# Weights turned as float32 and taken by Sign on ScalarE, tiles of 2 heads by 8 batches, and a new order of the stages, in a gated attention and FFN kernel

**Profiler page.** The page is one execution under the profiler, slowest core; times in us unless marked ns, Lnnn a source line. Parts: engine busy times, 40 slices in busy tenths (PEclk is TensorE's granted clock), DMA queues, the critical chain, the costliest instruction groups (busy, mean ns, idle before and its releaser), DMA issues.

```text
span 782.8 us, 15173 instructions
## 1 busy us (share of the span) xinstructions
PE 703.8 (90%) x4678; PEld 510.4 (65%) x4678; DVE 660.1 (84%) x1556; ACT 535.1 (68%) x916; POOL 581.0 (74%) x537
## 2 busy tenths in 40 slices
PE   0257568999999999999999999999999999999985
PEld 0247566677777777777777767777777677775442
DVE  0469879999998989898999999998989898999761
ACT  5445416586777786868787776777777868766882
POOL 0697576898879788878787878888787878773550
PEclk9958879999999999999999999999999999999998
DMA  7736614352534434253534342423344243331101
GB/s 283 206 113 207 220 45 117 75 141 53 126 85 117 100 96 121 71 130 70 131 71 129 73 128 68 128 77 119 95 105 110 74 130 74 75 80 43 28 16 39
DMA packets 39774, 81.55 MB, mean 104 GB/s; under 512 B 2128, under 2 KB 2128, under 8 KB 39088
## 3 DMA queue, kind: packets, MB, share of 16 engines
q1 hardware_dynamic: 39728, 80.98, 39.1%
HBM read 72.42 MB, written 8.55 MB: 103 GB/s over the span
## 4 chain that ended last, share of the span: by engine, by line
PE 79%; DVE 8%; DMA 8%; SPq 2%; issue 2%; ACT 1%; DVEq 0%; ACTq 0%
PE y_ps L469 30%; PE d_ps L430 14%; PE u_ps L445 13%; PE g_ps L445 13%; DMA toep<-kernel_rows 5%; PE t_ps L420 4%; PE t_ps L378 3%; DMA ctx_rows<-in_ctx_dram 2%; DVE oT L816 2%; PE t_ps L401 2%; DVE prod L782 1%; PE t_ps L410 1%; DVE h L732 1%; ACT hT L574 1%; DVE prod L797 1%
## 5 line engine op out<-in xcount | busy, mean ns | idle before, releaser
L469 PE MATMUL y_ps<-kv_hi,toep 128*128 128x288 f32 x1280 | 295.4, 311 | 17.0 <-DVE prod L805 9.3
L469 PEld LDWEIGHTS y_ps<-kv_hi,toep 128*128 128x128 f32 x1280 | 218.0, 193 | 24.8 <-issue 19.6
L1068 POOL TENSOR_TENSOR h<-h,wln 128x512 f32<-128x512 f32 x128 | 164.4, 1287 | 87.0 <-ACT sq_junk L627 87.0
L469 PE MATMUL y_ps<-kv_lo,toep 128*128 128x288 f32 x640 | 192.2, 300 | 0.0
L1092 POOL TENSOR_TENSOR kv_lo<-kv,kv_hi 128x1152 fp32r<-128x1152 f32 x64 | 170.9, 2670 | 3.8 <-ACT kv_hi L645 3.8
L816 DVE TENSOR_REDUCE oT<-prod 128x256 f32<-128x2048 f32 x64 | 146.0, 2282 | 0.1
L445 PE MATMUL g_ps<-wg,xT 128*128 128x512 f16 x512 | 131.8, 380 | 1.3 <-ACT h L637 1.3
L445 PE MATMUL u_ps<-wu,xT 128*128 128x512 f16 x512 | 131.9, 380 | 0.3
L469 PEld LDWEIGHTS y_ps<-kv_lo,toep 128*128 128x128 f32 x640 | 123.7, 193 | 1.1
L430 PE MATMUL d_ps<-wd,hT 128*128 128x512 f16 x512 | 122.4, 383 | 2.2 <-ACT hT L574 2.2
L637 ACT ACTIVATE h<-g_ps,g_scale 128x512 f32<-128x512 f32 x128 | 88.0, 687 | 53.1 <-PE g_ps L445 53.0
(11 more groups left out here) (120 smaller groups left out, 988.7 us busy)
## 6 DMA issues: line engine op xcount, KB each, us to landing
toep<-kernel_rows SPq DMA_DIRECT2D x64, 512.0 KB, 5.7
q_rows<-in_x_dram SPq DMA_DIRECT2D x32, 256.0 KB
ctx_rows<-in_ctx_dram SPq DMA_DIRECT2D x32, 256.0 KB
res_rows<-in_x_dram SPq DMA_DIRECT2D x32, 256.0 KB
out_dram<-out_rows SPq DMA_DIRECT2D x32, 256.0 KB
h<-in_L_ffn_w_up_dram SPq DMA_DIRECT2D x3, 1024.0 KB, 18.0
h<-in_L_ffn_w_down_dram SPq DMA_DIRECT2D x3, 1024.0 KB, 8.6
wu<-in_L_ffn_w_gate_dram SPq DMA_DIRECT2D x2, 1024.0 KB, 6.6
```

The source lines that it names most:

```text
L469: last = nc.tensor.matmul(dst, r[:, part, (NB - 1 - d) * P:(NB - d) * P], data[:, c:c + w], start=(d == 0 and m == 0), stop=(d == k and m ...
L1068: nc.gpsimd.tensor_tensor(part, part, wln[:, c * L:(c + 1) * L], ALU.mult).then_inc(b_done, 1)
```

**Timings so far.**

| | before |
|---|---|
| median of 3 runs | 784.38 us (783.3 to 785.27) |
| profiled execution, its time | 784.63 us |
| profiled execution, its span | 782.8 us, 15173 instructions |
| TensorE matmul busy | 703.8 us (90%) |
| VectorE busy | 660.1 us (84%) |
| GpSimd busy | 581.0 us (74%) |
| ScalarE busy | 535.1 us (68%) |
| mean granted TensorE clock | 0.97 |
| DMA | 81.55 MB, 104 GB/s over the span |

**Reference program.**

```python
# x, ctx: (16 batches, 256 rows, 512); 32 heads of 8 rows
def xattn(k, v, q, ssm_kernel, D):            # k = v = ctx, q = layernorm(x)
    kv = einsum('bhil,bhjl->bijhl', k_, v_)   # 36 different pairs of the 64
    y = causal convolution of kv along l with ssm_kernel[h]   (by FFT)
    out = einsum('bijhl,bhil->bjhl', y + kv * D, q_)
def bit_linear(x, w):                         # x to 8 bits by row, w to -1, 0, 1 times mean|w|
    s = 1 / clip(mean(abs(w)), 1e-5)
    qw = clip(round(w * s), -1, 1) / s
    return einsum('bsh,oh->bso', activation_quant(x), qw)
def ffn(x, w_gate, w_up, w_down, ln_weight):  # 512 -> 2048 -> 512
    h = silu(bit_linear(x, w_gate)) * bit_linear(x, w_up)
    return bit_linear(rms_norm(h, ln_weight), w_down)
x = x + tanh(g_xattn) * xattn(ctx, ctx, layernorm(x), ssm_kernel, D)
x = x + tanh(g_ffn) * ffn(layernorm(x), w_gate, w_up, w_down, ln_weight)
```

**Change tried.** A tile now holds 2 heads of all 8 batches of a group instead of 4 heads of 4 batches, so one tile's convolution, turning in and turning back depend on two heads alone; kT, qT and oT become one buffer for each tile. Of the weights, VectorE (for gate and up) or GpSimd (for down) rounds a piece in one pass; TensorE turns the rounded float32 rows themselves, four 128x128 blocks at a time, 48 times; ScalarE takes each bank with Sign and a bias of minus the large number, which gives -1, 0 or 1. The narrowing on VectorE and its taking of the weights are gone. The down weight's last two pieces are first loaded for their sums where the gate weight's pieces lay, and loaded a second time into FFN rows for the rounding. All engines get a new order of their stage, and there is one more stage at the start (-3). Lines with a plus or a blank in the lists of a stage are the new order in full.

```diff
-GH, GB, TB = 4, 8, 4
+GH, GB, TH = 4, 8, 2
 GROUPS = (H // GH) * (B // GB)
-TILES = GB // TB
-GROWS = GH * HD
+TILES = GH // TH
+GROWS, TROWS = GH * HD, TH * HD
...
-FIRST, FIRST_FULL, LAST_FULL, LAST = -2, 7, GROUPS - 1 - 1, GROUPS - 1 + 5
+FIRST, FIRST_FULL, LAST_FULL, LAST = -3, 7, GROUPS - 1 - 1, GROUPS - 1 + 5
...
-BANK_USES = [("x0", 3), ("q1", 1), ("b1", 3), ("h0b", 4), ("h0a", 4), ("k0", 0), ("x1", 3), ("k1", 0),
-             ("b0", 2), ("h1b", 4), ("h1a", 4), ("q0", 0)]
+BANK_USES = [("k1", 1), ("b0", 3), ("h1a", 5), ("h1b", 5), ("q0", 1), ("b1", 3), ("x0", 3), ("q1", 1),
+             ("h0a", 4), ("h0b", 4), ("k0", 0), ("x1", 3)]
...
-        kT = [sb(f"kT{i}", [P, LB * GH * EXT]) for i in range(2)]
-        qT = [sb(f"qT{i}", [P, LB * GH * EXT]) for i in range(2)]
+        kT = [sb(f"kT{i}", [P, LB * TH * EXT]) for i in range(2 * TILES)]
+        qT = [sb(f"qT{i}", [P, LB * TH * EXT]) for i in range(2 * TILES)]
...
-        late = [x1_both[:].rearrange("p a b c -> p (a b c)"), h[0][:], h[1][:], h[2][:]]
-        w_buf = [[w[:].rearrange("p a b -> p (a b)").bitcast(F32)[:, i * I:(i + 1) * I] for w in (wu, wd) for i in range(2)],
-                 late, late]
+        early = [w[:].rearrange("p a b -> p (a b)").bitcast(F32)[:, i * I:(i + 1) * I] for w in (wu, wd) for i in range(2)]
+        late = [rows[:] for rows in h]
+        w_buf = [early, late, late[2:] + early[2:]]
+        again = late[2:]
...
+        def summed_chunk(w, k):
+
+            return (k + 2) % 4 if w == 2 else k
+
+        def order(w, c, part):
+            return 16 * w + 4 * c + part
+
+        def rounded_rows(w, c):
+            return again[c - 2] if w == 2 and c >= 2 else w_buf[w][c]
+
+        def weight_bank(w, part):
+            return (g_ps, u_ps)[part % 2] if w < 2 else d_ps
+
+        def weight_home(w, c, part):
+            if w < 2:
+                return (wg, wu)[w][:, part:part + 1, c * L:(c + 1) * L]
+            return wd[:, 4 * part:4 * part + 4, c * P:(c + 1) * P]
+
...
-            b0 = GB * s.par(lag) + TB * t
-            return bass.AP(tensor=d.tensor, offset=s.quad(lag) * (GROWS * L) + b0 * ROWS * L,
-                           ap=[[ROWS * L, TB], [L, GROWS], [1, L]])
+            rows = GB * s.par(lag) * ROWS + TROWS * t
+            return bass.AP(tensor=d.tensor, offset=s.quad(lag) * (GROWS * L) + rows * L,
+                           ap=[[ROWS * L, GB], [L, TROWS], [1, L]])
...
-                    sp.wait_ge(w_turned, 2 * (4 * (w - 1) + c) + 2)
+                    sp.wait_ge(w_turned, (12, 16, 28, 32)[k])
...
+            def reload_weight(w, c):
+
+
+                sp.wait_ge(w_turned, 36 + 4 * (c - 2))
+                sp.dma_start(again[c - 2], A["w_down"].rearrange("(c p) n -> c p n", p=P)[c]).then_inc(w_in[w][c], 16)
+
...
+                store(s, 5, 0); load_ctx(s, 0, 0); load_residual(s, 2, 1); load_q(s, 0, 1); load_ctx(s, 0, 1)
                 if s.num == 0:
+                    load_weight(1, 0)
+                if s.num == -3:
+                    load_gates()
+                if s.num == 0:
+                    load_weight(1, 1); load_weight(1, 2); store_kernel(); load_weight(1, 3)
+                if s.num == 2:
+                    load_weight(2, 2); load_weight(2, 3)
+                load_toep(s, 1, 0); load_toep(s, 1, 1)
+                if s.num == 1:
                     load_weight(2, 0)
                 if s.num == -2:
+                    load_kernel()
+                store(s, 5, 1)
+                if s.num == 2:
+                    load_ln()
+                if s.num == 1:
                     load_weight(2, 1)
+                load_q(s, -1, 0)
                 if s.num == -1:
+                    load_weight(0, 0)
+                load_toep(s, 1, 2); load_residual(s, 1, 0); load_toep(s, 1, 3)
+                if s.num == 2:
+                    reload_weight(2, 2)
                 if s.num == -1:
+                    load_weight(0, 1); load_weight(0, 2); load_weight(0, 3)
+                if s.num == 2:
+                    reload_weight(2, 3)
...
-            def turn_weight(w, c):
-
-
-                pe.wait_ge(w_narrowed, 4 * w + c + 1)
-                narrow = w_buf[w][c].bitcast(BF16)
-                for half in range(2):
-
-                    wait(pe, w_taken, 2 * (4 * w + c) + half - 1)
-                    bank_w = (g_ps, u_ps)[half][:].bitcast(BF16)
-                    for q in range(8):
-
-                        at = (q % 4) * L + (2 * half + q // 4) * P if w < 2 else (8 * half + q) * P
-                        at += at // (I // 2) * (I // 2)
-                        last = nc.tensor.transpose(bank_w[:, q * P:(q + 1) * P], narrow[:, at:at + P], ident_bf)
-                    last.then_inc(w_turned, 1)
+            def turn_weight(w, c, part):
+
+
+                pe.wait_ge(w_rounded[w], c + 1)
+
+                wait(pe, w_taken, order(w, c, part) - (1 if w < 2 else 0))
+                rows = rounded_rows(w, c)
+                for q in range(4):
+                    at = q * L + part * P if w < 2 else (4 * part + q) * P
+                    last = nc.tensor.transpose(weight_bank(w, part)[:, q * P:(q + 1) * P], rows[:, at:at + P], ident[:])
+                last.then_inc(w_turned, 1)
 
...
-                    wait(pe, red_done, s.count(GH, lag, GH))
+                    pe.wait_ge(red_done, s.count(GH, lag, TH * (t + 1)))
...
-                        pe.wait_ge(w_taken, 24)
+                        pe.wait_ge(w_taken, 32)
...
+                if s.num == 4:
+                    turn_weight(2, 3, 3)
+                turn_k(s, 1, 1); gate(s, 4, 4)
+                if s.num == 2:
+                    turn_weight(1, 0, 0)
+                down(s, 5, 0, 1); up(s, 4, 4)
+                if s.num == 2:
+                    turn_weight(1, 0, 1)
+                gate(s, 4, 5)
+                if s.num == 2:
+                    turn_weight(1, 0, 2); turn_weight(1, 0, 3)
+                turn_back(s, 3, 0); conv(s, 2, 2); turn_h(s, 5, 1, 0); up(s, 4, 5); conv(s, 2, 3); turn_h(s, 5, 1, 1)
+                down(s, 5, 1, 0); gate(s, 4, 6)
+                if s.num == 2:
+                    turn_weight(1, 1, 0); turn_weight(1, 1, 1)
+                turn_q(s, 1, 0)
+                if s.num == 2:
+                    turn_weight(1, 1, 2)
+                down(s, 5, 1, 1)
+                if s.num == 2:
+                    turn_weight(1, 1, 3); turn_weight(1, 2, 0); turn_weight(1, 2, 1); turn_weight(1, 2, 2); turn_weight(1, 2, 3); turn_weight(1, 3, 0); turn_weight(1, 3, 1)
+                if s.num == 3:
+                    turn_weight(2, 0, 0)
+                if s.num == 2:
+                    turn_weight(1, 3, 2); turn_weight(1, 3, 3)
+                if s.num == 3:
+                    turn_weight(2, 0, 1)
                 turn_back(s, 3, 1)
+                if s.num == 3:
+                    turn_weight(2, 0, 2); turn_weight(2, 0, 3); turn_weight(2, 1, 0)
+                conv(s, 2, 4); up(s, 4, 6)
+                if s.num == 3:
+                    turn_weight(2, 1, 1); turn_weight(2, 1, 2); turn_weight(2, 1, 3)
+                conv(s, 2, 5)
+                if s.num == 1:
+                    turn_weight(0, 0, 0); turn_weight(0, 0, 1); turn_weight(0, 0, 2); turn_weight(0, 0, 3)
+                if s.num == 3:
+                    turn_weight(2, 2, 0)
+                turn_x(s, 3, 0); gate(s, 4, 7); up(s, 4, 7)
+                if s.num == 1:
+                    turn_weight(0, 1, 0); turn_weight(0, 1, 1)
+                if s.num == 3:
+                    turn_weight(2, 2, 1)
+                turn_q(s, 1, 1); gate(s, 3, 0)
+                if s.num == 1:
+                    turn_weight(0, 1, 2); turn_weight(0, 1, 3)
+                if s.num == 3:
+                    turn_weight(2, 2, 2)
+                if s.num == 1:
+                    turn_weight(0, 2, 0); turn_weight(0, 2, 1)
+                conv(s, 2, 6)
+                if s.num == 3:
+                    turn_weight(2, 2, 3)
+                up(s, 3, 0); conv(s, 2, 7); turn_h(s, 4, 0, 0)
+                if s.num == 1:
+                    turn_weight(0, 2, 2); turn_weight(0, 2, 3)
+                if s.num == 3:
+                    turn_weight(2, 3, 0)
+                gate(s, 3, 1); up(s, 3, 1)
+                if s.num == 1:
+                    turn_weight(0, 3, 0); turn_weight(0, 3, 1)
+                if s.num == 3:
+                    turn_weight(2, 3, 1)
+                turn_h(s, 4, 0, 1); gate(s, 3, 2); down(s, 4, 0, 0); turn_k(s, 0, 0)
+                if s.num == 1:
+                    turn_weight(0, 3, 2); turn_weight(0, 3, 3)
+                if s.num == 3:
+                    turn_weight(2, 3, 2)
+                conv(s, 1, 0); up(s, 3, 2); turn_x(s, 3, 1)
                 if s.num == 1:
                     total(1)
+                gate(s, 3, 3)
+                if s.num == 2:
+                    total(2)
                 if s.num == 0:
                     total(0)
```

(75 more changed lines are left out.)

**After the run.** The kernel now needs 1.2% less time.

The changed kernel takes 775.68 us (median of 4 runs, 773.18 to 777.12) against 784.83 us of the kernel before beside it: a ratio of 0.9877 (95% interval 0.9839 to 0.9915), some 9 us less. The span went from 782.8 to 772.8 us. TensorE's busy time rose from 703.8 to 708.2 us; its idle time fell from 79.0 to 64.6 us, and 12.9 of those 14.4 us lie in the first 160 us.

A forecast was written before the change was run, and what follows sets the result against it. TensorE's matrix work was taken to bound the middle, leaving all gain to the start: about 26 us less VectorE work and earlier rows, less what stays hidden, give 16 us; 784 - 16 = 768 us, range 753 to 791.

The forecast's parts named there:

- the changed tiles were taken as the same work: Whole kernel: same products and as many elements in every turned tile, so nothing expected from the middle; no size for tiles.
- VectorE's relief: Start, VectorE: 47 us of narrowing and takes go, about 21 us of roundings come back; about 26 us less work.
- The term that was named without a size: Start, TensorE: 192 turnings in float32, longer than in bfloat16, stand against the gain; no size given.
- most of ScalarE's takes hide: Start, ScalarE: 48 evictions of 0.69 us, 33 us, mostly hidden, as it is busy for only 30.0 of 80 us.
- The earlier loads: Start: 4 MB instead of 5 MB load ahead of the context, for which TensorE idled 17.8 us; no separate gain given.
- The middle: From 200 to 700 us: TensorE is busy for all 500 us, its work stays, so no difference is expected.
- the rival that put 1.5 us into each group: Middle: new order makes TensorE wait 1.5 us in each of 16 groups, 24 us, ending at 792 us; slower 0.23.

**Why the prediction was right in its range and wrong in its cause.**

- **The main cause.** The kernel got faster because a tile's rows lie in 8 blocks of DRAM instead of 4, and a row transfer then keeps about twice as many DMA engines busy. Two runs show it from two sides. With the new tiles alone, in the old order with the old weights and with every wait for four heads as before, the kernel took 770.69 us (ratio 0.983, 0.9795 to 0.9865). With the old tiles, weights and order, but each row transfer cut into four, it took 768.55 us (ratio 0.9803, 0.9768 to 0.9838). In the last store, where nothing but rows moves, the kernel before moved some 100 GB/s and the one with the new tiles some 190 GB/s; the store is awaited for 3.4 us instead of 5.3 us (3.3 us in the changed kernel).
- **Where the time was.** The Toeplitz rows, which are loaded behind the tiles' rows, were on the chain of work that ended last: in the first 170 us it held three of their transfers of 13.1 to 13.6 us, and with the new tiles alone it holds none. There the first convolution starts at 47.7 us instead of 54.5 us and the first gate product at 116.7 us instead of 126.6 us. Over the whole span TensorE's idle time fell from 79.0 to 69.1 us and its busy time from 703.8 to 698.9 us; from 40 to 120 us its granted clock was 0.83 instead of 0.75.
- **How the profile and the skill are read together here.** The Trainium skill says, on the page "DMA: Bandwidth & Descriptors", section "Why a DMA increments its semaphore by 16 and not by 1", that a transfer runs on the largest number of engines, up to 16, that divides the slowest dimension of both access patterns. By that page 4 blocks give 4 engines, 8 blocks 8, and one batch's 32 rows 16. The trace agrees for the first two: where the rate stands flat, 0.26 of the engines are busy before (35 to 42 us, 98 GB/s) and 0.53 with the new tiles alone (33 to 37 us, 197 GB/s). For one batch's rows no stretch stands flat; there the last store is awaited for 1.3 us.
- **The step that failed: the changed tiles were taken as the same work.** The prediction said that the change leaves the products and the turned elements as they are, and so gave the tiles no term. That is true of TensorE's work, but not of the transfers. Those had their rows in the profile before: the three Toeplitz transfers, 40 us of its chain up to 170 us.
- **The step that failed: VectorE's relief as the gain.** The prediction put the first gate product 16 us earlier by about 26 us less work on VectorE and the earlier rows. In the changed kernel it starts 6.4 us earlier, at 120.2 us. With the weights' new way alone (rounded on GpSimd, turned as float32, taken by ScalarE) VectorE was busy for 29.4 us from 40 to 120 us instead of 65.7 us, and yet the first gate product started 3.8 us later than before, at 130.4 us, and the kernel took 786.32 us (ratio 1.0018, 1.0003 to 1.0034).
- **The term that was named without a size: the float32 turnings.** They are busy for 31.8 us in the changed kernel, against 17.8 us of the bfloat16 ones. Of these 14.0 us only 4.4 us show in TensorE's whole busy time: its matmuls overlap in the trace, and the other products were shorter by some 3 us, added up by line. How much of that the higher granted clock gave (0.91 instead of 0.75 from 40 to 120 us) is not shown.
- **That most of ScalarE's takes hide: only about half.** In the changed kernel the 48 takes, which move the turned blocks out of PSUM, are 32 us of ScalarE's time (33 predicted), and TensorE waits 15.1 us for them; before, it waited 10.3 us for VectorE's. With the weights' new way alone it waited 15.0 us. VectorE's takes were no better in the new order: placed there, sixteen in a row for the gate and for the up weight, with the clip from below left out, the changed kernel took 816.78 us; other places were not run.
- **The earlier loads: half shown.** The first context turning starts at 21.7 us instead of 28.8 us. But with the new tiles and the weights' new way in the old order it starts at 26.6 us and the first gate product at 119.6 us, against 120.2 us in the changed kernel, so the earlier rows do not show there. With 5 MB ahead of the context instead of 4 the changed kernel waited for it until 23.7 us and took 778.31 us, a ratio (0.9874 to 0.9943) that its own (0.9839 to 0.9915) overlaps.
- **The middle: right.** TensorE is busy for 499.99 of the 500 us from 200 us on, so the new order made no wait there, and the rival that put 1.5 us into each group did not come.
- **The sum.** The transfers gave some 15 us (784.6 to 769.9 us with the tiles alone). The weights' new way took some 2 to 4 us of that back: 1.7 us with the old tiles, 3.7 us with the new ones (773.62 us), where the intervals just touch. The new order adds nothing that can be told from zero. This is worked out from the parts; the changed kernel with its transfers as before was not run. The measured 775.68 us lies in the predicted range of 753 to 791 us, but by luck: the gain of some 9 us, where 16 us were predicted, came from a part that had no term, and the part that had one gave none. The kernel before with each row transfer cut into four is, at 768.55 us, some 7 us faster than the changed kernel.

**What to carry to other kernels.**

When a change alters how rows are dealt to tiles, read the access pattern of the transfers as well as the compute work: count the outermost blocks, and look in the DMA view for plateaus at a fixed share of the engines (here 2 tenths at 98 GB/s). A kernel whose middle is full on TensorE, as this one, can still gain at both ends from shorter transfers. When several parts are changed at once, run each part alone, also the one that looks neutral.

**What the runs showed of the hardware that was not expected.**

- With row transfers of 256 KB in 4 blocks, about a quarter of the DMA engines was busy on the plateau (98 GB/s), with 8 blocks about half (197 GB/s). The time from VectorE's last instruction to the end of the span was 6.7 us before, 4.5 us with 8 blocks, and 3.8 us with four transfers of one batch each, although SyncE then issues four times as many.
- Turning the same 192 weight blocks kept TensorE busy for 17.8 us in bfloat16, 31.8 us in float32 in the changed kernel, and 34.5 us in float32 in the old order with the old tiles. From 40 to 120 us the granted clock was 0.75, 0.91 and 0.85, so type and clock are not told apart here.
